# Query scores in four steps over two PSUM banks, selector products in two row groups, and two key buffers, in a decoder layer

## The chip, the cores and the metric

The kernel runs on one core of one Trainium2 chip. The metric is device microseconds of one execution. Three executions of the kernel before gave a median of 556.03 us.

## What is computed

A post-norm decoder layer on 4096 tokens (64 sequences of 64, 128 channels): an RWKV block (time mixing, then channel mixing), cross-attention with 16 heads of 8, and a quantised gated FFN, each with a residual and a layer norm behind it. The change is in the cross-attention:

```python
wq = (q @ wq_w.T + wq_b).reshape(b, t, H, DH)
wk = (k @ wk_w.T + wk_b).reshape(b, t, H, DH)
wv = (v @ wv_w.T + wv_b).reshape(b, t, H, DH)
scores = jnp.einsum('bthd,bshd->bhts', wq, wk) / jnp.sqrt(jnp.float32(DH))
probs = jax.nn.softmax(scores, axis=-1)
attn = jnp.einsum('bhts,bshd->bthd', probs, wv)
x = _layernorm(x + attn.reshape(b, t, d) @ wo_w.T + wo_b)
```

The softmax subtracts each row's own largest score; the kernel finds it in a pass of its own.

## The kernel before

The tokens go through in eight chunks of 512 (8 sequences, 4 tiles of 128 tokens). The layer is cut into stages, and one `turn(n, k, m, following)` works on three chunks at once: chunk `n` in the time mixing, `k = n - 1` in the channel mixing and the projections of the attention, `m = n - 2` in the attention itself. Each engine has its own `turn`, an order written out by hand, and the engines meet at semaphores. There are two turns without a chunk in the attention, six full ones (n = 3 to 8), one without a new chunk (attention of chunk 7) and a last one with the attention of chunk 8 alone. The FFN of all chunks follows, since its quantisation needs the largest values over all tokens.

The attention of a chunk goes in two passes. In the first, `scores_by_query(m, u)` on TensorE (line 631, eight calls, u = 0 to 7) multiplies the queries of two sequences, in bf16 (`q_bf`), with the keys spread block by block (`Kbd`, written by eight DMAs of SyncE). A step takes one tile of 128 tokens (`t`) and one half of the heads (`half`): 64 of the 128 rows hold the channels of a half. Its two matmuls (64x64 stationary, 512 columns) fill one whole bank, `ST[half]`, one sequence on each half of the partitions. `maximum_score(m, u)` on VectorE (line 1454) reduces that bank, 128 partitions by 8 heads by 64 keys, to eight negated maxima in `nm`. Step u waits for maximum u - 2, as the two banks alternate:

```python
if u >= 2:
    pe.wait_ge(s.nmax, 8 * m + (u - 9))
t, half = divmod(u, 2)
```

`maxima(m)` transposes `nm` (line 646), and ACT copies the result to `nmT`, 16 rows (line 949). In the second pass `scores(m, pair)` (line 653) computes the scores again with the keys on the partitions, eight matmuls of 64x64 by 256 columns in f32 (keys `kT`, queries spread in `Qbd`), and then adds the negated maximum of each query and head by 16 selector products: `selT`, 128x128 in bf16 with ones in the row of a head, times 64 columns of `nmT`. ACT's `probabilities` (line 847) takes the exponential of both banks. Four pairs of sequences make a chunk; `values` and `sums` follow.

The order of the work around it: on TensorE (line 705) the eight steps stand between `normed2` and `normed1` (transposes), `context_key`, `hidden2` 0 and 1 (two of four products of the channel mixing) and `key` (the key of the time mixing); then come `hidden2` 2 and 3, `maxima`, `receptance` and the first `scores`. On VectorE (line 1479) the eight maxima stand between `mix_k2`, `mix_k` and `mix_r2` (line 1334, inputs of products of the same turn); behind the last one come `mix_r`, `mix_v`, the statistics of the next chunk and the scans of the recurrence. The last step of VectorE's turn is `largest(m)` (line 1476), the largest value of the finished chunk, which waits for ACT's normalisation (`norm3`, tile `x3_all`, shown as x_all). So it stands right in front of the next turn's first maximum. `mix_k2` and `mix_r2` wait for POOL's `difference2` (line 1174).

ACT's `context_key` (line 917) writes the key of chunk k to `key_next`, POOL's `narrow_key` makes the bf16 copy `k_bf`, and at the end of the turn ACT's `keep_key` (line 921) copies `key_next` to `kT`, when the scores of the chunk before are done:

```python
def keep_key(n):
    act.wait_ge(s.key_next, n)
    after_last(act, s.st_psum, n, 4)
    f(kT, key_next, ACT.Identity).then_inc(s.kT, 1)
```

All matmuls are issued by one helper (line 487), all ACT work by another (line 815).

Of the kernel before, what the change touches and what calls it, by code (L numbers as in the profile page):

```python
# [63 lines left out]
class Semaphores:  # L64

    def __init__(self, new):
# [79 lines left out]
        self.kT = new("kT")  # L146
# [69 lines left out]
def decoder_layer(nc, x, ctx_in, par, att_w, f_kw, f_rw, f_vw, xatt_w, xo_b, w_gate, w_up, w_down, out):  # L216
# [8 lines left out]
    with ExitStack() as stack:  # L225
# [96 lines left out]
        ctx_tok, key_next, dT = (own() for _ in range(3))  # L322
# [7 lines left out]
        leadT, numT, denT, erT, x2_tok, s2x, x1T, qT, ctxT, kT, oT = (own() for _ in range(11))  # L330
# [94 lines left out]
        def _(sp):  # L425
# [28 lines left out]
            def spread(n, at):  # L454
                after_last(sp, s.sa_psum, n, 8)
# [29 lines left out]
        def _(pe):  # L485
# [145 lines left out]
            def scores_by_query(m, u):  # L631

                if u == 0:
                    pe.wait_ge(s.kbd_in, 16 * HR * m)
                    pe.wait_ge(s.q_bf, m)
                    after_last(pe, s.probs, m, 4)
                if u >= 2:
                    pe.wait_ge(s.nmax, 8 * m + (u - 9))
                t, half = divmod(u, 2)
                for q in range(2):  # L640
                    seq = 2 * t + q
                    last = mm(ST[half][T * q:T * (q + 1), :], q_bf[ROWS[half], T * seq:T * (seq + 1)],
                              Kbd[ROWS[half], :, T * seq:T * (seq + 1)])
                last.then_inc(s.sa_psum, 1)

            def maxima(m):
                after_last(pe, s.yb, m)
                pe.wait_ge(s.nmax, 8 * m)
                for t in range(NT):
                    last = pe.transpose(DEN.bitcast(BF16)[0:H, P * t:P * (t + 1)], nm[:, t, :], identb[:, :])  # L650
                last.then_inc(s.nmT_psum, 1)

            def scores(m, pair):

                if pair == 0:
                    pe.wait_ge(s.nmax, 8 * m)
                    pe.wait_ge(s.nmT, m)
                    pe.wait_ge(s.kT, m)
# [3 lines left out]
                for q in range(2):  # L662
                    now = slice(T * (2 * pair + q), T * (2 * pair + q + 1))
                    for hp in range(2):
                        for half in range(2):
                            mm(ST[half][T * hp:T * (hp + 1), N // 2 * q:N // 2 * (q + 1)], kT[ROWS[half], now],
                               Qbd[ROWS[half], hp:HR:2, now], q == 0, False)
# [37 lines left out]
            def turn(n, k, m, following):  # L705
# [4 lines left out]
                run(scores_by_query, m, 1)  # L710
                run(scores_by_query, m, 2)
                run(normed1, n)
                run(scores_by_query, m, 3)
                run(context_key, k)
                run(scores_by_query, m, 4)
                run(hidden2, k, 0)
                run(scores_by_query, m, 5)
                run(hidden2, k, 1)
# [941 lines left out]
```

## Time and profile before

| what | us |
|---|---|
| three runs: median (lowest to highest) | 556.03 (550.19 to 560.33) |
| the profiled execution, and its span from first to last instruction | 547.44, 545.5 |
| TensorE busy | 380.3 (70%) |
| VectorE busy | 358.7 (66%) |
| ACT busy | 307.2 (56%) |
| POOL busy | 179.9 (33%) |

The mean granted clock of TensorE was 0.847 of 2.4 GHz. The six full turns lie between some 83 us and 320 us of the span, the last turn ends at about 396, and the rest is the FFN. Times in rows are microseconds from the start of the span; a line `x4` joins four like instructions, and the duration is that from the first one's start to the last one's end. A bracket behind a row names the idle time of the engine just before it and what ended it. A matmul in f32 is two records in the trace, one in bf16 a single one.

### The profile page before, as it was taken

The page shows a single profiled execution, that of the slowest core. Times are in us where ns is not written, and L with a number is a line of the kernel's source. Part 1 is how long each engine was busy: PE and PEld are TensorE (multiplying, and loading weights), DVE is VectorE, ACT ScalarE, POOL GpSimd, SP SyncE. Part 2 cuts the span into 40 slices and gives each one's busy share as a digit, 9 for nine tenths or more (in the row PEclk, how much of TensorE's full clock was granted, in tenths as well). Part 3 has the DMA queues.
Part 4 walks back from the last instruction along what each step waited for, and adds up shares of the span by engine and source line. Part 5 has one row for each costly group of instructions (what it writes and reads, how often), then busy time and mean ns, then how long its engine had stood idle before and what let it go on. Part 6 is the DMA issues. An engine that isn't in the chain of part 4 may idle for free.

```text
span 545.5 us, 9069 instructions
## 1 busy us (share of the span) xinstructions
PE 380.3 (70%) x3481; PEld 224.1 (41%) x3481; DVE 358.7 (66%) x720; ACT 307.2 (56%) x436; POOL 179.9 (33%) x296
## 2 busy tenths in 40 slices
PE   1524849988979979979979979867399860100683
PEld 0212533662653743743643735634244320000583
DVE  5266943975957957958957752340356699799484
ACT  2142743864865774765755656343276996394462
POOL 5036073064273371381371260220100233000097
PEclk9956975998998997998988988978779896555698
DMA  2600010010010010010010100000000000000023
GB/s 85 214 1 0 1 29 20 1 32 19 2 31 19 2 40 11 4 42 8 7 45 2 31 20 11 1 20 2 0 1 1 0 0 1 0 0 0 0 60 96
DMA packets 17253, 11.72 MB, mean 21 GB/s; under 512 B 2862, under 2 KB 15163, under 8 KB 17211
## 3 DMA queue, kind: packets, MB, share of 16 engines
q1 hardware_dynamic: 17210, 11.16, 6.9%
q8 instruction: 27, 0.44, 0.4%
q14 instruction: 16, 0.12, 0.1%
HBM read 5.91 MB, written 2.10 MB: 15 GB/s over the span
## 4 chain that ended last, share of the span: by engine, by line
PE 37%; DVE 29%; ACT 15%; POOL 8%; issue 5%; SPq 2%; DMA 2%; POOLq 0%; DVEq 0%; ACTq 0%
PE ps L487 34%; DVE mx L1570 6%; ACT arena L815 4%; ACT x3T_all L815 4%; POOL rr L1133 3%; DVE arena L1576 3%; DVE lnst L1306 2%; ACT work L815 2%; ACT x_all L815 2%; DVE nm L1457 2%; DVE trio L1356 2%; DMA x_all<-in_x 2%; PE ps L542 2%; POOL n2t L1145 2%; ACT trio L815 1%
## 5 line engine op out<-in xcount | busy, mean ns | idle before, releaser
L815 ACT ACTIVATE arena<-ps 128x512 f32<-128x512 f32 (+4 forms) x129 | 95.9, 749 | 84.1 <-PE ps L487 78.1
L487 PE MATMUL ps<-x3T_all,wT 128*128 128x512 f32 x160 | 85.7, 674 | 8.0 <-ACT arena L815 4.9
L1130 POOL TENSOR_TENSOR ve<-mv,power_c 128x4 f32<-128x4 f32 x40 | 10.1, 253 | 192.8 <-DVE mv L1312 192.8
L1457 DVE TENSOR_REDUCE nm<-ps 128x8 bf16<-128x512 f32 x64 | 42.8, 688 | 36.9 <-PE ps L487 35.8
L815 ACT ACTIVATE work<-arena,qi 128x1536 int16<-128x1536 f32 x32 | 48.6, 1563 | 24.9 <-DVE qi L1558 14.3
L1570 DVE TENSOR_REDUCE mx<-arena 128x1 f32<-128x1536 f32 x32 | 55.3, 1746 | 11.1 <-ACT arena L815 11.1
L487 PEld LDWEIGHTS ps<-x3T_all,wT 128*128 128x128 f32 x160 | 31.2, 211 | 46.5 <-issue 33.1
L1133 POOL TENSOR_TENSOR rr<-ve,power_c 128x4 f32<-128x4 f32 x40 | 42.7, 1067 | 0.0
L487 PE MATMUL ps<-diag,ones_sq 128*128 128x128 f32 x10 | 3.4, 440 | 55.3 <-DVE diag L1536 55.3
L487 PE MATMUL ps<-arena,q_bf 64*64 64x512 bf16 x128 | 29.7, 484 | 16.1 <-issue 8.5
L487 PE MATMUL ps<-arena,work 64*64 64x256 f32 x512 | 35.9, 397 | 5.5 <-ACT arena L815 4.0
L1159 POOL TENSOR_TENSOR trio<-arena 128x512 f32<-128x512 f32 x8 | 10.7, 1341 | 75.0 <-DVE arena L1352 75.0
L487 PE MATMUL ps<-arena 128*32 128x64 f32 (+1 forms) x1152 | 34.3, 264 | 1.5 <-ACT arena L815 1.5
L487 PE MATMUL ps<-wT,arena 128*128 128x128 f32 x256 | 30.6, 278 | 0.0
L487 PE MATMUL ps<-mixed,wT 128*128 128x512 f32 x48 | 28.2, 680 | 2.9 <-DVE mixed L1334 2.9
L487 PE MATMUL ps<-work,wT 128*128 128x512 f32 x32 | 25.8, 899 | 6.2 <-ACT work L815 6.2
L487 PEld LDWEIGHTS ps<-arena,q_bf 64*64 64x64 bf16 x128 | 7.2, 111 | 55.2 <-DVE nm L1457 34.5
L487 PEld LDWEIGHTS ps<-wT,arena 128*128 128x128 f32 x256 | 29.2, 192 | 0.8 <-ACT arena L815 0.8
L487 PEld LDWEIGHTS ps<-arena 128*32 128x32 f32 x1152 | 21.2, 109 | 12.6 <-issue 9.2
L487 PE MATMUL ps<-wT,trio 128*128 128x128 f32 x160 | 22.2, 293 | 5.6 <-DVE trio L1415 4.3
L487 PEld LDWEIGHTS ps<-diag,ones_sq 128*128 128x128 f32 x10 | 2.4, 293 | 57.2 <-DVE diag L1536 56.7
L487 PEld LDWEIGHTS ps<-arena,work 64*64 64x64 f32 x512 | 16.9, 135 | 21.7 <-ACT arena L815 10.4
(148 smaller groups left out, 794.3 us busy)
## 6 DMA issues: line engine op xcount, KB each, us to landing
work<-in_ctx SPq DMA_DIRECT2D x8, 256.0 KB, 3.0
arena<-work SPq DMA_DIRECT2D x64, 32.0 KB, 1.8
arena<-k_bf SPq DMA_DIRECT2D x64, 16.0 KB, 1.9
out_dram<-x_tok SPq DMA_DIRECT2D x4, 256.0 KB, 2.3
out_dram<-n2t SPq DMA_DIRECT2D x4, 256.0 KB, 2.3
x_all<-in_x SPq DMA_DIRECT2D x1, 256.0 KB, 2.8
arena<-in_L_attn_f_kw SPq DMA_DIRECT2D x1, 256.0 KB, 2.9
arena<-in_L_attn_f_vw SPq DMA_DIRECT2D x1, 256.0 KB, 3.0
```

The costliest lines, as they stand in the source:

```text
L487: return pe.matmul(o, lhsT, rhs, start=start, stop=stop, skip_group_check=True)
L542: last = pe.transpose(bank[:, P * t:P * (t + 1)], src[:, P * t:P * (t + 1)], ident[:, :])
L815: return nc.scalar.activation(o, i, func, bias=bias, scale=scale)
L1130: g.tensor_tensor(ve[:, at, :], mv[:, at, :, 1], power_c[:, 2:3].broadcast_to(each), ALU.add).then_inc(L.root, 1)
L1133: g.tensor_tensor(rr[:, at, :], ve[:, at, :], power_c[:, 1:2].broadcast_to(each), ALU.pow).then_inc(L.root, 1)
L1145: last = g.tensor_scalar(toks(dst)[:, t, :], toks(src)[:, t, :], negm[:, at, t:t + 1], rr[:, at, t:t + 1], ALU.add, ALU.mult)
L1159: g.tensor_tensor(seqs(argB), steps(kpad), steps(p2p), ALU.subtract).then_inc(s.argb, 1)
L1306: last = v.bn_stats(lnst[:, at, t, :], tile_of(t))
L1356: v.scalar_tensor_tensor(out=seqs(argA), in0=before(p2p), scalar=wcol[:, 1:2], in1=steps(p2p), op0=ALU.add, op1=ALU.subtract).then_inc(s.a ...
L1457: v.tensor_reduce(nm[:, t, 8 * half:8 * (half + 1)], ST[half].rearrange("p (h t) -> p h t", t=T), AX.X, ALU.max, negate=True).then_inc(s.n ...
L1570: v.tensor_reduce(mx[:, k, n - 1:n], hidden_of(buf, n), AX.X, ALU.max, apply_absolute_value=True).then_inc(done, 1)
L1576: v.tensor_tensor(hidden_of(G, n), s16[b], hidden_of(q16, n), ALU.mult).then_inc(s.gs, 1)
```

## The change

The eight steps become four. A step takes one tile and both halves: four matmuls of 64x64, one in each quarter of the array, which fill both banks. One maximum reduces both banks together. Step t waits for maximum t - 1. `nm` gets 40 columns per tile, of which the heads of the first half use 0 to 7 and those of the second 32 to 39 (the others are zeroed once), so that after the transposes the maxima of the halves lie in two groups of 32 rows; `selT` and `nmT` are used in these groups, and the selector products alternate between them and between the banks. ACT writes the key to one of two buffers, and `keep_key` goes.

```diff
-        leadT, ..., qT, ctxT, kT, oT = (own() for _ in range(11))
+        leadT, ..., qT, ctxT, oT = (own() for _ in range(10))
+        kT = [own() for _ in range(2)]
-        selT = sb("selT", [P, H, T], BF16)
-        nm = sb("nm", [P, NT, H], BF16)
+        selT = sb("selT", [P, HR, T], BF16)
+        GROUP = 32
+        MROWS = GROUP + HR
+        nm = sb("nm", [P, NT, MROWS], BF16)
...
-            def scores_by_query(m, u):
-
-                if u == 0:
+            def scores_by_query(m, t):
+
+                if t == 0:
                     pe.wait_ge(s.kbd_in, 16 * HR * m)
                     pe.wait_ge(s.q_bf, m)
                     after_last(pe, s.probs, m, 4)
-                if u >= 2:
-                    pe.wait_ge(s.nmax, 8 * m + (u - 9))
-                t, half = divmod(u, 2)
+                if t >= 1:
+                    pe.wait_ge(s.nmax, 4 * m + (t - 4))
                 for q in range(2):
                     seq = 2 * t + q
-                    last = mm(ST[half][T * q:T * (q + 1), :], q_bf[ROWS[half], T * seq:T * (seq + 1)],
-                              Kbd[ROWS[half], :, T * seq:T * (seq + 1)])
+                    for half in range(2):
+                        last = mm(ST[half][T * q:T * (q + 1), :], q_bf[ROWS[half], T * seq:T * (seq + 1)],
+                                  Kbd[ROWS[half], :, T * seq:T * (seq + 1)])
                 last.then_inc(s.sa_psum, 1)
...
-                    for j in range(NPAIR):
-                        half, jj = divmod(j, NPAIR // 2)
+                    for jj in range(NPAIR // 2):
                         at = N // 2 * q + T * jj
-                        last = mm(ST[half][:, at:at + T], selT[:, 2 * j:2 * j + 2, :].rearrange("p a t -> p (a t)"),
-                                  nmT[:, now], False, True)
+                        for half in range(2):
+                            group = slice(GROUP * half, GROUP * (half + 1))
+                            last = mm(ST[half][:, at:at + T],
+                                      selT[group, 2 * jj:2 * jj + 2, :].rearrange("p a t -> p (a t)"),
+                                      nmT[group, now], False, True)
...
             def context_key(n):
                 act.wait_ge(s.kp_psum, n)
-                f(key_next, RC, ACT.Identity, bias=col(BK)).then_inc(s.key_next, 1)
-
-            def keep_key(n):
-                act.wait_ge(s.key_next, n)
-                after_last(act, s.st_psum, n, 4)
-                f(kT, key_next, ACT.Identity).then_inc(s.kT, 1)
+                after_last(act, s.k_bf, n)
+                if n > 2:
+                    act.wait_ge(s.st_psum, 4 * (n - 2))
+                f(kT[n % 2], RC, ACT.Identity, bias=col(BK)).then_inc(s.key_next, 1)
...
-            def maximum_score(m, u):
-                t, half = divmod(u, 2)
-                dve.wait_ge(s.sa_psum, 8 * m + (u - 7))
-                v.tensor_reduce(nm[:, t, 8 * half:8 * (half + 1)], ST[half].rearrange("p (h t) -> p h t", t=T),
-                                AX.X, ALU.max, negate=True).then_inc(s.nmax, 1)
+            def maximum_score(m, t):
+                dve.wait_ge(s.sa_psum, 4 * m + (t - 3))
+                v.tensor_reduce(nm[:, t, :].rearrange("p (g r) -> p g r", r=HR)[:, 0:MROWS // HR:GROUP // HR, :],
+                                ps[:, 6:8, :].rearrange("p g (h t) -> p g h t", t=T), AX.X, ALU.max,
+                                negate=True).then_inc(s.nmax, 1)
```

The orders of TensorE and VectorE are written anew. TensorE in a full turn before, from the second and third step (four matmuls `arena,q_bf`) to `hidden2` 2 and 3; `ident,n1t` is `normed1`, `work,wT` is `context_key`, `x3T_all,wT` are the products `hidden2`, and `mixed,wT` is `key`:

```order
L487 MATMUL ps<-arena,q_bf 64x512 x4
L542 MATMUL ps<-ident,n1t 128x128 x4
L487 MATMUL ps<-arena,q_bf 64x512 x2
L487 MATMUL ps<-work,wT 128x512
L487 MATMUL ps<-arena,q_bf 64x512 x2
L487 MATMUL ps<-x3T_all,wT 128x512
L487 MATMUL ps<-arena,q_bf 64x512 x2
L487 MATMUL ps<-x3T_all,wT 128x512
L487 MATMUL ps<-arena,q_bf 64x512 x2
L487 MATMUL ps<-mixed,wT 128x512
L487 MATMUL ps<-arena,q_bf 64x512 x2
L487 MATMUL ps<-x3T_all,wT 128x512 x2
```

The same place with the change, from the second step on:

```order
L489 MATMUL ps<-arena,q_bf 64x512 x4
L544 MATMUL ps<-ident,n1t 128x128 x4
L489 MATMUL ps<-work,wT 128x512
L489 MATMUL ps<-arena,q_bf 64x512 x4
L489 MATMUL ps<-x3T_all,wT 128x512 x2
L489 MATMUL ps<-arena,q_bf 64x512 x4
L489 MATMUL ps<-mixed,wT 128x512
L489 MATMUL ps<-x3T_all,wT 128x512 x2
```

The steps in front of `context_key`, between the two hidden products and behind `key` are gone; `key` has moved behind the last step.

VectorE in a full turn before, from the first maximum (`nm<-ps`) to `mix_r` and `mix_v` (`mixed` x2); the other `x3T_all` and `mixed` rows are `mix_k2`, `mix_k` and `mix_r2`:

```order
L1457 TENSOR_REDUCE nm<-ps 128x8 x3
L1334 SCALAR_TENSOR_TENSOR x3T_all<-x3T_all,par_c,arena 128x512
L1457 TENSOR_REDUCE nm<-ps 128x8 x2
L1334 SCALAR_TENSOR_TENSOR mixed<-work,par_c,arena 128x512
L1457 TENSOR_REDUCE nm<-ps 128x8 x2
L1334 SCALAR_TENSOR_TENSOR x3T_all<-x3T_all,par_c,arena 128x512
L1457 TENSOR_REDUCE nm<-ps 128x8
L1334 SCALAR_TENSOR_TENSOR mixed<-work,par_c,arena 128x512 x2
```

With the change:

```order
L1457 TENSOR_REDUCE nm<-ps 128x2x8
L1335 SCALAR_TENSOR_TENSOR x3T_all<-x3T_all,par_c,arena 128x512
L1457 TENSOR_REDUCE nm<-ps 128x2x8
L1335 SCALAR_TENSOR_TENSOR mixed<-work,par_c,arena 128x512
L1457 TENSOR_REDUCE nm<-ps 128x2x8
L1335 SCALAR_TENSOR_TENSOR x3T_all<-x3T_all,par_c,arena 128x512
L1457 TENSOR_REDUCE nm<-ps 128x2x8
L1335 SCALAR_TENSOR_TENSOR mixed<-work,par_c,arena 128x512 x2
```

One maximum stands in front of each mix; three of them stood in front of the first one before.

## Rows read from the trace of the kernel before

**Rows 1.** Chain that ended last: starts of four turns (start, duration, what).

```profile
163.03 1.66 ACT x_all L815 x4
...
201.63 1.66 ACT x_all L815 x4
...
241.55 1.66 ACT x_all L815 x4
...
319.76 1.66 ACT x_all L815 x4
```

**Rows 2.** The same chain inside the turn that starts at 201.63.

```profile
204.00 0.61 DVE nm L1457
...
206.33 8.06 PE ps L487 x18
214.41 0.69 DVE nm L1457
215.11 1.32 DVE mixed L1334 x2
...
229.35 5.08 PE ps L487 x72
```

**Rows 3.** Timeline of TensorE in that turn (start, duration, line, operation, count, idle before).

```profile
204.65 0.64 PE L487 MATMUL ps<-arena,q_bf 64*64 64x512 bf16 x2 [1.04 <-DVE nm L1457]
...
208.83 0.63 PE L487 MATMUL ps<-arena,q_bf 64*64 64x512 bf16 x2
209.39 1.87 PE L487 MATMUL ps<-x3T_all,wT 128*128 128x512 f32 x2
...
212.58 0.40 PE L487 MATMUL ps<-arena,q_bf 64*64 64x512 bf16 x2
212.91 1.12 PE L487 MATMUL ps<-mixed,wT 128*128 128x512 f32 x2
213.97 0.40 PE L487 MATMUL ps<-arena,q_bf 64*64 64x512 bf16 x2
...
216.22 0.39 PE L650 MATMUL ps<-identb,nm 128*16 128x128 bf16 x4
...
217.59 1.09 PE L487 MATMUL ps<-arena,work 64*64 64x256 f32 x16
218.62 0.64 PE L487 MATMUL ps<-arena,selT 128*128 128x64 bf16 x16
219.09 1.14 PE L487 MATMUL ps<-wT,x3T_all 128*128 128x128 f32 x8
```

**Rows 4.** Costliest groups (line, operation, count, busy, mean ns of one, idle before).

```profile
L1457 DVE TENSOR_REDUCE nm<-ps 128x8 bf16<-128x512 f32 x64 | 42.8, 688 | 36.9 <-PE ps L487 35.8
...
L1570 DVE TENSOR_REDUCE mx<-arena 128x1 f32<-128x1536 f32 x32 | 55.3, 1746 | 11.1 <-ACT arena L815 11.1
```

**Rows 5.** Timelines of POOL, TensorE, ACT and VectorE: work beside the changed steps.

```profile
204.61 1.03 POOL L1174 TENSOR_TENSOR x3T_all<-arena 128x512 f32<-128x512 f32 x1
...
220.07 1.02 PE L487 MATMUL ps<-mixed,wT 128*128 128x512 f32 x2
...
200.47 0.69 ACT L815 ACTIVATE work<-ps,par_c 128x512 f32<-128x512 f32 x1 [0.76 <-PE ps L487]
...
222.38 0.68 DVE L1376 TENSOR_TENSOR arena<-arena,ps 128x512 f32<-128x512 f32 x1
```

**Rows 6.** Timelines of VectorE and TensorE in the last turn.

```profile
360.86 5.56 DVE L1457 TENSOR_REDUCE nm<-ps 128x8 bf16<-128x512 f32 x8 [1.33 <-PE ps L487]
...
366.56 0.59 PE L650 MATMUL ps<-identb,nm 128*16 128x128 bf16 x4 [0.88 <-DVE nm L1457]
```

**Rows 7.** Stretches: length, busy time of PE, PEld, DVE, ACT, POOL, granted clock, DMA share, GB/s.

```profile
166.60:169.60 3.00, 3.00 (x8) 1.00 (x6) 1.94 (x3) 0.78 (x1) 1.48 (x2) 0.50 0.11 33
...
205.20:210.40 5.20, 5.20 (x13) 1.96 (x12) 2.94 (x5) 1.47 (x2) 1.48 (x2) 0.50 0.06 19
211.60:216.00 4.40, 4.40 (x12) 1.41 (x12) 3.63 (x6) 2.02 (x4) 0.00 (x0) 1.00 0.01 4
```

More of the change, by code:

```diff
@@ L145, in __init__ @@
         self.key_next = new("key_next")
-        self.kT = new("kT")
         self.k_bf = new("k_bf")
@@ L321, in decoder_layer @@
         wpad, aap, bbp = (own(NP) for _ in range(3))
-        ctx_tok, key_next, dT = (own() for _ in range(3))
+        ctx_tok, dT = (own() for _ in range(2))
         n1t = alone("n1t"); n2t = alone("n2t"); x1_tok = alone("x1_tok"); x1c = alone("x1c")
@@ L329, in decoder_layer @@
         argA, argB, zT = (trio[:, k, :] for k in range(3))
-        leadT, numT, denT, erT, x2_tok, s2x, x1T, qT, ctxT, kT, oT = (own() for _ in range(11))
+        leadT, numT, denT, erT, x2_tok, s2x, x1T, qT, ctxT, oT = (own() for _ in range(10))
+        kT = [own() for _ in range(2)]
         q_bf = alone("q_bf", N, BF16); k_bf = alone("k_bf", N, BF16); nmT = tile(N, BF16)
-        selT = sb("selT", [P, H, T], BF16)
-        nm = sb("nm", [P, NT, H], BF16)
+        selT = sb("selT", [P, HR, T], BF16)
+        GROUP = 32
+        MROWS = GROUP + HR
+        nm = sb("nm", [P, NT, MROWS], BF16)
         ones2 = carve(64).rearrange("p (j n) -> p j n", j=2)
@@ L647, in maxima @@
                 after_last(pe, s.yb, m)
-                pe.wait_ge(s.nmax, 8 * m)
+                pe.wait_ge(s.nmax, 4 * m)
                 for t in range(NT):
-                    last = pe.transpose(DEN.bitcast(BF16)[0:H, P * t:P * (t + 1)], nm[:, t, :], identb[:, :])
+                    last = pe.transpose(DEN.bitcast(BF16)[0:MROWS, P * t:P * (t + 1)], nm[:, t, :], identb[:, :])
                 last.then_inc(s.nmT_psum, 1)
@@ L655, in scores @@
                 if pair == 0:
-                    pe.wait_ge(s.nmax, 8 * m)
+                    pe.wait_ge(s.nmax, 4 * m)
                     pe.wait_ge(s.nmT, m)
-                    pe.wait_ge(s.kT, m)
+                    pe.wait_ge(s.key_next, m)
                     pe.wait_ge(s.qbd_in, 16 * HR * m)
@@ L665, in scores @@
                         for half in range(2):
-                            mm(ST[half][T * hp:T * (hp + 1), N // 2 * q:N // 2 * (q + 1)], kT[ROWS[half], now],
+                            mm(ST[half][T * hp:T * (hp + 1), N // 2 * q:N // 2 * (q + 1)], kT[m % 2][ROWS[half], now],
                                Qbd[ROWS[half], hp:HR:2, now], q == 0, False)
@@ L710, in turn @@
                 run(scores_by_query, m, 1)
+                run(normed1, n)
+                run(context_key, k)
                 run(scores_by_query, m, 2)
-                run(normed1, n)
+                run(hidden2, k, 0)
+                run(hidden2, k, 1)
                 run(scores_by_query, m, 3)
[L714 to L718, printed above, removed]
-                run(scores_by_query, m, 6)
                 run(key, n)
-                run(scores_by_query, m, 7)
                 run(hidden2, k, 2)
@@ L950, in maxima @@
                 act.wait_ge(s.nmT_psum, m)
-                f(nmT[0:H, :], DEN.bitcast(BF16)[0:H, 0:N], ACT.Identity).then_inc(s.nmT, 1)
+                f(nmT[0:MROWS, :], DEN.bitcast(BF16)[0:MROWS, 0:N], ACT.Identity).then_inc(s.nmT, 1)
             def reciprocal3(m):
@@ L1003, in turn @@
                 run(transposed_x1, k)
-                run(keep_key, k)
                 run(query, k)
@@ L1255, in _ @@
             v.memset(nmT, 0.0)
+            v.memset(nm[:, :, :], 0.0)
             v.memset(bvb, 0.0)
@@ L1269, in _ @@
             dve.wait_ge(s.consts_set, 2)
-            v.tensor_copy(selT[:, :, :], identb[:, 0:H].unsqueeze(2).broadcast_to([P, H, T])).then_inc(s.consts_set, 1)
+            for half in range(2):
+                group = slice(GROUP * half, GROUP * (half + 1))
+                last = v.tensor_copy(selT[group, :, :], identb[group, GROUP * half:GROUP * half + HR].unsqueeze(2).broadcast_to([GROUP, HR, T]))
+            last.then_inc(s.consts_set, 1)
             v.memset(Vbd, 0.0).then_inc(s.vbd_zero, 1)
@@ L1481, in turn @@
                 run(maximum_score, m, 0)
+                run(mix_k2, k)
                 run(maximum_score, m, 1)
+                run(mix_k, n)
                 run(maximum_score, m, 2)
-                run(mix_k2, k)
+                run(mix_r2, k)
                 run(maximum_score, m, 3)
-                run(maximum_score, m, 4)
-                run(mix_k, n)
-                run(maximum_score, m, 5)
-                run(maximum_score, m, 6)
-                run(mix_r2, k)
-                run(maximum_score, m, 7)
                 run(mix_r, n)
```

4 lines of the change are left out of this document (2 added, 2 removed).

## The prediction

> **What bounds the kernel now.** I read the chain that ended last first, then the timelines of TensorE and VectorE in one full turn, then the mean of one maximum, the last turn, and the granted clock by stretches. The profiled execution took 547.44 us around a span of 545.5; the three runs have a median of 556.03, 1.6% above it, so the sum below is made against 547.44 and its difference put on the median.
>
> Six turns hold three chunks at once. They are the part the change touches. The reader should see in [rows 1] that a turn begins with the ACT normalisation of block 3 and repeats every 38.6 to 39.9 us: 201.63 - 163.03 = 38.60, 241.55 - 201.63 = 39.92, and (319.76 - 163.03) / 4 = 39.18 on average. In [rows 2], the turn from 201.63, the chain goes to VectorE's first maximum (204.00, behind the largest value of the chunk before), then to TensorE for 8 us from 206.33, back to VectorE at 214.41 for the last maximum, through `mix_r` and `mix_v` (215.11) and the rest of VectorE's and ACT's recurrence work, and comes back to TensorE only at 229.35. So two times decide a turn: when TensorE may start its second batch of query scores, and when VectorE is done with the last maximum. TensorE is hardly idle between: it waited 1.04 us for the first maximum at 204.65 [rows 3] and is dense from there to the transposes of the maxima at 216.22.
>
> **The change part by part.** First the new maximum, 128x1024 over two banks, which no row has. One of 512 takes 688 ns in the mean and the one of 1536 takes 1746 [rows 4], so 1024 more elements cost 1.06 us and 512 more 0.53: 1.22 us. The ends are 0.69 (both banks at once) and 1.38 (twice the small one); I take 1.22, on the line between the two rows. Eight of 0.69 become four of 1.22, 5.5 against 4.9 us of VectorE, but the first now ends 0.53 us later, and with it the wait of TensorE at 204.65.
>
> The new step of four 64x64 matmuls has no row either. A pair of today costs from 212.58 to 212.91, 0.33 us, at the full clock, and from 208.83 to 209.39, 0.56 us, at half [rows 3]. The ends for four are one pair's time (0.33), if all four run side by side, and two pairs' (0.66). The nearest row is the batch of scores at 217.59: 16 records of 256 columns in the same four positions, in the same order of halves, in 1.03 us to 218.62. The key product takes 1.06 us for 2 records of 512 on the whole array (212.91 to 213.97), so 0.27 for one of 256; sixteen in a row would be 4.2 us, and 1.03 is a quarter. So four positions do run together, and I take 0.33 (0.56 at half clock).
>
> Between TensorE's wait and the last maximum stand six pairs today, three at half clock (durations of 0.63 or 0.64) and three at full (0.40): 3 x 0.56 + 3 x 0.33 = 2.67. Three steps remain, two at half clock: 2 x 0.56 + 0.33 = 1.45. That saves 1.22. The key product is moved behind the last step, 1.06 us more off the way to the last maximum; nothing waits for the key there, since VectorE has `mix_r`, `mix_v` and four statistics before its scan. Today it ends at 206.33 + 8.06 = 214.39 [rows 2]. The last step so ends at 214.39 + 0.53 - 1.22 - 1.06 = 212.64. The maximum then takes 1.22, and `mix_r` starts at about 213.9 instead of 215.11: 1.2 us earlier in each full turn. TensorE itself is 1.22 - 0.53 = 0.7 us earlier at the transposes of the maxima.
>
> What is late next? VectorE gains 0.5 us on TensorE. Its product with the value waits for the value product; that ends at 220.07 + 1.02 = 221.09 and VectorE reads it at 222.38 [rows 5], 1.3 us later, so 0.5 is covered. `mix_k2` now stands in front of the second maximum and waits for POOL's difference, which ends at 204.61 + 1.03 = 205.64 [rows 5]; the first maximum ends at 205.14, so VectorE idles 0.5 and the second maximum ends near 207.6. TensorE has the transposes and the context key product between, over 2 us at half clock, so the third step doesn't wait; at full clock this cover shrinks to about 1.7 us against 1.9 of `mix_k2` and maximum, and would cost 0.2 to 0.3. Between the third and last step lie two hidden products, 2.1 us at full clock, over one mix and one maximum: no wait. I take 1.2 for each of six turns: -7.2.
>
> The turn without a new chunk (from 319.76) has no `mix_r` chain; TensorE leads it and saves two pairs at half clock and one at full, less the later start: 0.56 + 0.56 + 0.33 - 0.53 = 0.9. That is -0.9.
>
> The last turn has no other work to put between steps. Its eight maxima overlap the pairs and take 5.56 us from 360.86 [rows 6], and the transposes of the maxima start at 366.56. Now steps and maxima alternate: 4 x 1.22 + 3 x 0.64 (a pair at half clock from start to end, [rows 3], plus some 0.05 of handing over) = 7.0. That is +1.5.
>
> By the Trainium skill, "TensorEngine Tiling (Array Packing)", section Performance Considerations, tiling speeds up TensorE but not the evacuation of PSUM. That speaks against the change, and [rows 6] agree: where only scores and maxima are left, four side by side gain nothing, as the maxima set the 5.56 us.
>
> The selector products keep their number, 16 from 218.62 to 219.09, 0.47 us [rows 3]. With 32 rows in two row groups the ends are 0.24 (two side by side) and some 0.57; I take 0.37, near the row. In full turns one group of four is on the path, the one after the chain returns at 229.35; in the turn without a new chunk about three, in the last four: 13 x -0.1 = -1.3, between -3 and +1.3.
>
> By the skill's page "TensorE: Matmul & The Clock Gate", section LDWEIGHTS, loading a stationary block takes time by its columns and not its rows, so 32 rows would save nothing and the sum would lose 1.3; its part 3 lets a load overlap a running matmul where the row groups differ, which would give up to the 3. No row of before tells which wins.
>
> The key kept in two buffers drops one ACT copy a turn. ACT waits 0.76 us for TensorE right behind it, before the query at 200.47 [rows 5], so its 0.6 us is worth nothing. The wider transposes, the 40-row copy and the set-up of the new tiles change partitions, not lengths: nothing.
>
> Sum: -7.2 - 0.9 + 1.5 - 1.3 = -7.9, so 539.5 for an execution like the profiled one, and 548 on the median.
>
> **The rivals.** *Four do not run together (slower).* If the new steps take two pairs' time, full turns save only the moved key: 214.39 + 0.53 - 1.06 + 1.22 = 215.1, nothing gained at `mix_r`; the turn without a new chunk loses 0.5, the last 1.5 + 3 x 0.56 = 3.2: +3.7, 560. It decides from a step of 0.6 us at full clock. For it: no row has bf16 operands at 512 columns in four positions. Against it: the score batch above.
>
> *TensorE's clock.* Each turn the clock goes from 2.4 to 1.2 GHz after TensorE's idle pieces before and after the first pair: 0.50 granted at 166.6 to 169.6 and 205.2 to 210.4, and 1.00 again from 211.6 [rows 7]. The turn with the shorter low stretch took 38.60, the one with the longer 39.92: 1.3 us. The wait before the second step grows from 1.04 to 1.57, which speaks for long stretches in all six; half of the four turns of [rows 1] have the short one (their sum is two of 38.6 and two of 39.6 to 39.9), so three of six would grow by 1.3: +4, 552. If all are short instead, the three others shrink by 1.3: -4, 544, and with selectors two by two 1.7 less, 542, over 2% faster.
>
> *TensorE keeps the pace.* If the covered waits are closer than the timelines show, VectorE's lead is lost and a full turn gains TensorE's 0.7: -4.2 - 0.9 + 1.5 - 1.3 = -4.9, 551. Against it: the 1.3 us of cover; for it, ACT's exponentials between the score batches, which move with TensorE.
>
> **How the numbers follow.** Forecast (545 to 551 by itself) 0.47; longer clock stretches 0.13, 552; TensorE's pace 0.12, 551; short stretches and quick selectors 0.2, 542; four not together 0.08, 560. The runs of before lie between 550.19 and 560.33, 1.8%, so about 2% can be told from no change: below 545 is faster, above 567 slower. The fast case and the forecast's lower edge give 0.25 for faster, the slow rival with a long clock 0.06 for slower, 0.69 for within. The range of 540 to 558 leaves out the slow rival and the end of the fast one.
>
> **What would show it.** In the profile after: maxima of 1.2 us, four of them per turn; a step of four no longer than 0.45 us at full clock (0.65 would be the slow rival); `mix_r` 9.9 us after the first maximum starts, against 215.11 - 204.00 = 11.1 today; turns of about 37.9; eight maxima's place in the last turn taken by four over 7 us; the selectors' 0.47. Turns of 39 or more with these durations in place, or no step shorter than two pairs, would prove me wrong.

## The result, and the profile after

The changed kernel takes 537.95 us (median of four runs, 537.09 to 539.95), the kernel before 555.65 (the three runs above and one more, 550.19 to 560.33). The ratio is 0.972, 95% interval 0.964 to 0.980: faster by 2.8%. The forecast was 548 with a range of 540 to 558, so the time lies under the range, and the gain is over twice the one forecast. The ratios leave out executions more than 1.5% above the quickest of a kernel, which for the kernel before are part of its ordinary spread of over 2%, so medians and ends stand beside them. All 49 executions of the kernel before on record have a median of 554.2 (547.40 to 561.13); against that the gain is 16 us.

Profiled execution against profiled execution the gain is only 547.44 - 537.49 = 9.95, close to the 7.9 of the sum. The miss is between the profiled execution of before and its median. The page of the kernel after, with its span, its granted clock and the group of the maxima:

```profile
span 535.7 us, 9031 instructions
...
PEclk9955875998998999979979979957689895555698
...
L1457 DVE TENSOR_REDUCE nm<-ps 128x16 bf16<-128x1024 f32 x32 | 39.0, 1220 | 19.5 <-PE ps L489 19.5
```

The wide maximum takes 1220 ns, as estimated from [rows 4]. The chain of the kernel after has the turns' starts, to be read against [rows 1]:

```profile
121.83 1.66 ACT x_all L815 x4
...
158.89 1.66 ACT x_all L815 x4
...
195.97 1.66 ACT x_all L815 x4
...
232.35 1.66 ACT x_all L815 x4
...
308.21 1.66 ACT x_all L815 x4
...
343.48 1.65 ACT x_all L815 x4
```

Four turns from 158.89 to 308.21 take 37.33 each; it was 39.18. The turn from 195.97 takes 36.38, the one before it 37.08. The chain inside the turn from 195.97, the counterpart of [rows 2]:

```profile
198.33 1.14 DVE nm L1457
...
199.52 0.41 PE ps L489 x4
...
206.16 1.32 DVE mixed L1335 x2
...
220.40 4.85 PE ps L489 x72
```

From the first maximum to `mix_r` it is 206.16 - 198.33 = 7.8 us, where it was 11.1 and 9.9 had been forecast. The two turns ran at different clocks, though: the one before had 5.2 us at 0.50 [rows 7], this one none. With the clock held in both (below), the same stretch is 8.3 before (200.26 to 208.52) and 7.8 after. TensorE's timeline of that turn, beside [rows 3]:

```profile
199.52 0.41 PE L489 MATMUL ps<-arena,q_bf 64*64 64x512 bf16 x4 [1.91 <-DVE nm L1457]
...
201.96 0.41 PE L489 MATMUL ps<-arena,q_bf 64*64 64x512 bf16 x4 [0.58 <-DVE nm L1457]
...
204.42 0.41 PE L489 MATMUL ps<-arena,q_bf 64*64 64x512 bf16 x4
204.76 1.13 PE L489 MATMUL ps<-mixed,wT 128*128 128x512 f32 x2
...
209.95 0.41 PE L489 MATMUL ps<-arena,selT 32*128 32x64 bf16 x16
210.28 1.16 PE L489 MATMUL ps<-wT,x3T_all 128*128 128x128 f32 x8
```

A step of four costs 204.76 - 204.42 = 0.34 us, what a pair cost: the four do run side by side. Sixteen selectors cost 0.33 instead of 0.47. The wait before the second step has grown to 1.91, and there is a new one of 0.58 before the third, which the forecast had hidden behind the context key product. The first consists of the old wait, the 0.53 by which the wide maximum is longer, and the 0.34 of the second pair, which no longer runs in front of it: 1.04 + 0.53 + 0.34 = 1.91. The forecast's 1.57 left the pair out. The second comes from VectorE, which waits for POOL's two differences in front of the mixes that now precede the second and third maximum; the first of these waits delays the second maximum, and with it the third step.

```profile
200.01 0.75 DVE L1335 SCALAR_TENSOR_TENSOR x3T_all<-x3T_all,par_c,arena 128x512 f32<-128x512 f32 x1 [0.55 <-POOL x3T_all L1171]
...
202.48 0.75 DVE L1335 SCALAR_TENSOR_TENSOR mixed<-work,par_c,arena 128x512 f32<-128x512 f32 x1 [0.58 <-POOL work L1152]
```

Now the granted clock (the column behind POOL) of whole turns. Kernel after, three full turns and the last one:

```profile
158.90:196.00 37.10, 32.05 (x390) 19.02 (x390) 28.40 (x61) 24.56 (x42) 17.01 (x30) 0.95 0.07 19
196.00:232.40 36.40, 30.58 (x390) 18.66 (x390) 28.31 (x61) 24.55 (x42) 17.02 (x30) 1.00 0.07 20
232.40:270.70 38.30, 33.31 (x390) 19.75 (x390) 28.39 (x61) 24.51 (x42) 16.96 (x30) 0.91 0.06 18
...
343.50:379.60 36.10, 20.05 (x315) 11.27 (x312) 8.22 (x15) 10.46 (x18) 3.27 (x6) 0.70 0.03 8
```

The kernel before, two full turns and the last one, the same view:

```profile
163.00:201.60 38.60, 34.58 (x390) 20.13 (x390) 28.85 (x65) 25.09 (x42) 17.05 (x30) 0.96 0.06 18
201.60:241.60 40.00, 35.88 (x390) 20.47 (x390) 28.95 (x65) 25.16 (x43) 17.14 (x30) 0.91 0.06 18
...
357.20:389.50 32.30, 19.65 (x314) 10.94 (x312) 8.49 (x19) 10.42 (x17) 3.26 (x6) 0.82 0.03 9
```

VectorE's busy time hardly differs between turns of one kernel; TensorE's, and the length, go with the clock. At 0.95 or 0.96 a turn went from 38.6 to 37.1; at 1.00 the kernel after needs 36.4, and the profiled kernel before has no such turn. The last turn went the other way: 36.1 for 32.3, partly at 0.70 for 0.82. In that turn four maxima of 1.23 us alternate with the steps, from 347.19 to the end of the fourth at 353.11 + 1.23 = 354.34:

```profile
347.19 1.23 DVE L1457 TENSOR_REDUCE nm<-ps 128x16 bf16<-128x1024 f32 x1 [1.34 <-PE ps L489]
...
353.11 1.23 DVE L1457 TENSOR_REDUCE nm<-ps 128x16 bf16<-128x1024 f32 x1 [0.75 <-PE ps L489]
```

That is 7.15 us against 5.56 [rows 6], the +1.5 forecast. The rest of the 3.8 goes with the lower clock, but is not shown by itself.

The profiles' difference by stages: 2.5 us up to the first start listed (124.36 before, 121.83 after), 9.0 in the five full turns to 308.21 (195.4 against 186.4), 2.1 in the turn without a new chunk (37.40 against 35.27), -3.8 in the last: 9.8 with what the FFN differs by, the difference of the spans.

### The profile page after: what moved, and what is told of

It reads as the page before. It is cut to its first block, busy times and chain, and to the rows that moved or that the text cites. A ratio compares the mean times of both kernels' runs of the same rounds, so it can differ in the third digit from the quotient of the medians.

```text
span 535.7 us, 9031 instructions
## 1 busy us (share of the span) xinstructions
PE 361.6 (68%) x3481; PEld 218.6 (41%) x3481; DVE 355.9 (66%) x690; ACT 302.5 (56%) x428; POOL 179.4 (33%) x296
## 4 chain that ended last, share of the span: by engine, by line
PE 33%; DVE 32%; ACT 15%; POOL 9%; issue 5%; SPq 3%; DMA 2%; POOLq 0%; DVEq 0%; ACTq 0%
PE ps L489 31%; DVE mx L1567 7%; ACT arena L815 5%; ACT x3T_all L815 4%; DVE nm L1457 4%; POOL rr L1130 3%; DVE arena L1573 3%; DVE lnst L1307 3%; ACT work L815 2%; ACT x_all L815 2%; DVE trio L1357 2%; DMA x_all<-in_x 2%; POOL n2t L1142 2%; PE ps L544 2%; POOL x_tok L1142 1%
## 5 line engine op out<-in xcount | busy, mean ns | idle before, releaser
L489 PE MATMUL ps<-x3T_all,wT 128*128 128x512 f32 x160 | 83.4, 668 | 7.7 <-ACT arena L815 4.9
L1567 DVE TENSOR_REDUCE mx<-arena 128x1 f32<-128x1536 f32 x32 | 55.3, 1746 | 11.1 <-ACT arena L815 11.1
L489 PEld LDWEIGHTS ps<-x3T_all,wT 128*128 128x128 f32 x160 | 33.2, 217 | 52.0 <-issue 37.4
L1457 DVE TENSOR_REDUCE nm<-ps 128x16 bf16<-128x1024 f32 x32 | 39.0, 1220 | 19.5 <-PE ps L489 19.5
L489 PE MATMUL ps<-arena,work 64*64 64x256 f32 x512 | 38.1, 416 | 6.4 <-ACT arena L815 4.6
L489 PE MATMUL ps<-arena 128*32 128x64 f32 (+1 forms) x1152 | 35.1, 269 | 1.5 <-ACT arena L815 1.5
L489 PE MATMUL ps<-arena,q_bf 64*64 64x512 bf16 x128 | 16.2, 496 | 25.1 <-DVE nm L1457 16.5
L489 PE MATMUL ps<-work,wT 128*128 128x512 f32 x32 | 24.2, 848 | 6.2 <-ACT work L815 6.2
L489 PEld LDWEIGHTS ps<-arena,work 64*64 64x64 f32 x512 | 17.7, 142 | 23.3 <-ACT arena L815 11.0
L1464 DVE TENSOR_TENSOR work<-ps,x3T_all 128x512 f32<-128x512 f32 x8 | 5.5, 692 | 32.0 <-ACT x3T_all L815 32.0
```

The lines of the kernel that those rows point to most:

```text
L489: return pe.matmul(o, lhsT, rhs, start=start, stop=stop, skip_group_check=True)
L1457: v.tensor_reduce(nm[:, t, :].rearrange("p (g r) -> p g r", r=HR)[:, 0:MROWS // HR:GROUP // HR, :], ps[:, 6:8, :].rearrange("p g (h t) -> ...
L1567: v.tensor_reduce(mx[:, k, n - 1:n], hidden_of(buf, n), AX.X, ALU.max, apply_absolute_value=True).then_inc(done, 1)
```

## The experiments

Theory A: executions of the kernel before differ by how long TensorE's clock is low in its full turns; the profiled one was a quick one, and the change makes the kernel lose less to the clock. The rivals: the extra time of the median lies elsewhere, or one part (the selectors, the four side by side) is worth far more than the sum says.

**The kernel before once more, no edit.**

> The kernel before, unchanged, profiled and timed once more. Theory A (the profiled execution of before was a quick one, and executions differ by how long TensorE's clock stays low in a turn): times between 547 and 560, and a profile whose full turns differ from 38.6 us where the granted clock is low for longer. Theory B (the extra 8 us of the median lie outside the six full turns, in the start or the FFN): full turns of 38.6 to 39.9 again, and the difference to 547 elsewhere.

558.71 us (558.17 to 560.04, four runs); other executions beside it had a median of 555.13 and ends of 547.40 and 560.49 (13). Three of its full turns:

```profile
126.70:166.80 40.10, 36.04 (x390) 20.46 (x390) 28.93 (x65) 25.14 (x43) 17.07 (x30) 0.91 0.06 18
166.80:208.60 41.80, 37.73 (x390) 20.64 (x390) 28.84 (x65) 25.16 (x43) 17.09 (x30) 0.88 0.06 17
...
248.70:290.40 41.70, 37.73 (x390) 20.60 (x390) 28.80 (x65) 25.11 (x42) 16.97 (x30) 0.88 0.06 17
```

The same program has turns of 40.1 at 0.91 and 41.8 at 0.88. VectorE, ACT and POOL are busy for the same time as in the 38.6 at 0.96; TensorE is busy 3.1 us longer, which is the length. The five full turns listed take 203.6 us, 195.4 in the first profile. The last turn starts at 366.13 and ends at 401.3, 35.1 at a clock of 0.73 instead of 32.3 at 0.82. Theory A holds: the profiled execution of before was the quick end.

**Without the selectors, and without the steps.** Each takes one part out of the change; what is left is otherwise as changed.

```diff
-                        for half in range(2):
-                            group = slice(GROUP * half, GROUP * (half + 1))
-                            last = mm(ST[half][:, at:at + T], selT[group, 2 * jj:2 * jj + 2, :]..., nmT[group, now], False, True)
+                        last = mm(ST[half][:, at:at + T], selT[:, 2 * j:2 * j + 2, :]..., nmT[:, now], False, True)
```

> The change without its selector part (16 products of 128 rows, as before). Theory A: a batch of selectors costs 0.47 us instead of 0.33 and 13 batches stand on the path, so 1.8 us over the changed kernel, 539.8. Rival: the selectors carry most of the gain that the forecast missed (8 us or more over it, 546 and up).

539.27 (537.86 to 539.45), 1.3 over the changed kernel: the size forecast, though the ends overlap. At the same clock of 0.95 its turns take 37.35, those of the changed kernel 37.07.

```diff
-                run(scores_by_query, m, 1)
-                run(normed1, n)
-                run(context_key, k)
-                run(scores_by_query, m, 2)
...
+                run(scores_by_query, m, 1)
+                run(scores_by_query, m, 2)
+                run(normed1, n)
+                run(scores_by_query, m, 3)
+                run(context_key, k)
+                run(scores_by_query, m, 4)
...
```

> The change with the eight steps, eight maxima and the order of before; selectors in two row groups and two key buffers kept. Theory A: 1.8 us under the kernel before, ratio 0.996 or so, and as wide a spread of its executions as the kernel before has. Rival (the selectors carry the gain): ratio under 0.985.

551.71 (546.93 to 559.87, ten runs) against 555.13 beside it, ratio 0.996 (0.990 to 1.001). So selectors and key buffers give little, the spread of before is back, and nearly all of the gain comes with the steps.

**The largest value behind the first maximum.**

```diff
                 run(maximum_score, m, 0)
+                if m is not None and m > 1:
+                    run(largest, m - 1)
                 run(mix_k2, k)
...
-                run(largest, m)
+                if n is None and k is None:
+                    run(largest, m)
```

> The changed kernel with the largest value of a chunk taken behind the first maximum of the next turn instead of in front of it. Theory A: the first maximum starts with the first step's end, 1.2 us earlier, TensorE's wait of 1.9 us before the second step shrinks to 0.7, and a full turn loses up to 1 us: 5 to 6 us under the changed kernel, 532. Rival: the second maximum then waits for POOL's difference behind mix_k2 anyway, and nothing comes of it (within 1.5 us).

535.06 (534.02 to 536.16), 2.9 under the changed kernel, half of what was expected. Its chain runs through POOL's difference (line 1171) in front of the first `mix_k2`, as the rival had it; at full clock a turn takes 36.1 against 36.4.

**What of the steps: the order, side by side, or the wide maximum.** First the new order with pairs and single-bank maxima, two for one:

```diff
-                run(scores_by_query, m, 1)
+                run(scores_by_query, m, 2)
+                run(scores_by_query, m, 3)
                 run(normed1, n)
                 run(context_key, k)
-                run(scores_by_query, m, 2)
+                run(scores_by_query, m, 4)
+                run(scores_by_query, m, 5)
...
```

> The changed kernel with its order of steps and mixes, its selectors and key buffers, but with the eight pairs and eight single-bank maxima of before, two of each where the change has one. Theory A (the shorter path of the last maximum, key behind it, is half of what the steps give; side by side the other half): between the kernel without the new steps (551.7) and the changed one, 545. Rival (all lies in the four matmuls side by side): 550 or more.

536.12 (534.78 to 536.44), ratio 0.974 (0.968 to 0.979) to the kernel before beside it: under both expectations, 1.8 under the changed kernel and 15.6 under the kernel without the steps. The 1.8 is the last turn, 33.8 in this profile and 36.1 in that of the changed kernel. So the order carries the whole gain; four matmuls side by side and the wide maximum together carry none. TensorE in a turn whose clock falls (1.44 and 0.87 us are long for these products):

```profile
201.05 1.44 PE L489 MATMUL ps<-work,wT 128*128 128x512 f32 x2
202.42 0.87 PE L489 MATMUL ps<-arena,q_bf 64*64 64x512 bf16 x4
203.22 2.83 PE L489 MATMUL ps<-x3T_all,wT 128*128 128x512 f32 x4
```

At low clock there is no idle time in front of the third batch; at full clock the changed kernel waits 0.58 there. In the new order part of TensorE's slow time goes into a wait that VectorE and POOL set anyway; in the old order TensorE is dense at that place [rows 3].

What a low stretch costs can be read from two turns of one kernel. The changed kernel in the turn from 158.89, at 0.95, to be read beside the one at 1.00 above:

```profile
162.44 0.41 PE L489 MATMUL ps<-arena,q_bf 64*64 64x512 bf16 x4 [1.91 <-DVE nm L1457]
...
163.27 1.63 PE L489 MATMUL ps<-work,wT 128*128 128x512 f32 x2
164.87 0.64 PE L489 MATMUL ps<-arena,q_bf 64*64 64x512 bf16 x4
165.44 2.72 PE L489 MATMUL ps<-x3T_all,wT 128*128 128x512 f32 x4
168.09 0.41 PE L489 MATMUL ps<-arena,q_bf 64*64 64x512 bf16 x4
```

From the second step to the last it is 5.65 us instead of 4.90 (199.52 to 204.42). TensorE's work takes 1.33 longer, the wait of 0.58 is gone, and the turn is 0.70 longer. The kernel without the steps has the old order, and one turn at 1.00 beside a slower one:

```profile
125.24:162.09 36.85, 32.34 (x390) 18.91 (x390) 28.76 (x65) 24.59 (x42) 17.06 (x30) 1.00 0.07 20
162.09:201.68 39.59, 35.09 (x390) 19.67 (x390) 28.93 (x65) 24.59 (x42) 17.05 (x30) 0.91 0.06 18
```

There the stretch from the third pair to the last grows from 6.47 (128.27 to 134.74) to 9.23 (165.11 to 174.34), and the turn by the same 2.7: nothing is hidden. At the same 0.91 the changed kernel's turn is only 1.9 longer (38.3 against 36.4).

Then four side by side with two maxima:

```diff
-                v.tensor_reduce(nm[:, t, :]..., ps[:, 6:8, :]..., AX.X, ALU.max, negate=True).then_inc(s.nmax, 1)
+                for half in range(2):
+                    v.tensor_reduce(nm[:, t, GROUP * half:GROUP * half + HR], ST[half]..., AX.X, ALU.max, negate=True).then_inc(s.nmax, 1)
```

> The changed kernel with four matmuls side by side in a step, but two maxima of one bank each behind it. Theory A (a maximum over two banks costs as much VectorE time as two in a row, 1.2 us): the changed kernel's time within 2 us, 538. Rival (the one wide maximum saves a fixed cost four times a turn): 3 us or more over it.

539.52 (537.64 to 540.79), 1.6 over: one wide maximum (1.22 us) is worth little more than two in a row (1.28), as expected.

**TensorE kept busy.** These kernels have products on TensorE whose result nobody reads, into the bank of the denominators while that is free:

```diff
+            def warm(m, count):
+                after_last(pe, s.yb, m)
+                for _ in range(count):
+                    mm(DEN[:, 0:P], wT[:, W_K, :], wT[:, W_V, :])
...
+                run(warm, m, 4)
                 run(scores_by_query, m, 0)
                 run(normed2, k)
                 run(scores_by_query, m, 1)
+                run(warm, m, 3)
                 run(scores_by_query, m, 2)
```

> The kernel before plus seven 128x128 f32 products a turn whose result nobody reads, four in TensorE's idle time before the first pair and three in that before the third. Theory A (the 13 us between executions of before, and 8 of the 17 us of the result, are low clock behind TensorE's idle time): the clock stays at 2.4 GHz in the full turns, these take about 37.5 to 38 us each in spite of the added work, the executions lie closer together, and the median falls to 543 or below. Rival (added work is only added work): the kernel before's median or more.

534.59 (533.98 to 536.77), ratio 0.972 (0.966 to 0.978): with seven more products a turn, and nothing else changed, the kernel before is as quick as the changed one, and its spread is down to 2.8 us. Two of its turns:

```profile
160.90:198.00 37.10, 34.85 (x406) 21.40 (x404) 28.73 (x65) 25.11 (x43) 17.05 (x30) 1.00 0.07 20
198.00:235.00 37.00, 34.74 (x405) 21.40 (x404) 28.73 (x65) 25.07 (x42) 16.94 (x30) 1.00 0.07 20
```

The clock is 1.00 in all full turns, which take 37.05 (160.93 to 197.97 to 235.02); in the last turn it is 0.82. The idle time of 1.04 before the third pair is 0.18, filled by the products (`wT` with `wT`):

```profile
199.88 0.94 PE L487 MATMUL ps<-wT 128*128 128x128 f32 x6
201.00 0.40 PE L487 MATMUL ps<-arena,q_bf 64*64 64x512 bf16 x2 [0.18 <-DVE nm L1464]
```

The same in the changed kernel, with four and six products:

```diff
+                run(warm, m, 4)
                 run(scores_by_query, m, 0)
                 run(normed2, k)
+                run(warm, m, 6)
                 run(scores_by_query, m, 1)
```

> The changed kernel plus ten such products a turn, four before the first step and six before the second. Theory A: low stretches of 3.4 to 6.8 us in five of its six full turns go, 1.3 us a turn, so 5 to 7 us under the changed kernel, 532. Rival (its turns do not hang on the clock any more): its time, or over it by the added work that does not fit, 538 to 541.

531.54 (530.15 to 532.17), 6.4 under the changed kernel. Then two kernels at held clock: first the changed order with the key in front of the last step again, and under it the changed order with pairs and single-bank maxima:

```diff
-                run(scores_by_query, m, 3)
                 run(key, n)
+                run(scores_by_query, m, 3)
```

```diff
-                run(scores_by_query, m, 1)
+                run(scores_by_query, m, 2)
+                run(scores_by_query, m, 3)
                 run(normed1, n)
...
```

> The changed kernel with the ten unread products a turn (531.5) and the time mixing's key back in front of the last step. With the clock held at 2.4 GHz this shows the path alone. Theory A (the key's 1.06 us is off the way to the last maximum): each of six full turns grows by 0.7 to 1.06, 4 to 6 us over, 536 to 538. Rival (the order matters only through the clock): within 1.5 us of 531.5.

> The order of the changed kernel with eight pairs and eight single-bank maxima (536.1), plus seven unread products a turn. Theory A (four side by side and one wide maximum give nothing where VectorE leads, and lose 1.5 to 2 us in the last turn): full turns within 0.3 us of the 36.38 of the changed kernel with unread products, and 1 to 2 us under its 531.5, 530. Rival (side by side gives its 1.2 us a turn once the clock is out of the way): full turns of 37 and more, 534.

535.38 (535.16 to 536.98) and 532.07 (531.79 to 532.57). ACT's rows that begin two neighbouring turns, for the changed kernel held busy, then for the key in front, then for pairs:

```profile
159.93 1.65 ACT L822 ACTIVATE x_all<-x3T_all,shift,rr 128x128 f32<-128x128 f32 x4 [0.47 <-POOL shift L1140]
...
196.30 1.65 ACT L822 ACTIVATE x_all<-x3T_all,shift,rr 128x128 f32<-128x128 f32 x4 [0.47 <-POOL shift L1140]
```

```profile
161.25 1.65 ACT L822 ACTIVATE x_all<-x3T_all,shift,rr 128x128 f32<-128x128 f32 x4 [0.47 <-POOL shift L1140]
...
198.25 1.65 ACT L822 ACTIVATE x_all<-x3T_all,shift,rr 128x128 f32<-128x128 f32 x4 [0.47 <-POOL shift L1140]
```

```profile
160.60 1.65 ACT L826 ACTIVATE x_all<-x3T_all,shift,rr 128x128 f32<-128x128 f32 x4 [0.47 <-POOL shift L1144]
...
197.18 1.65 ACT L826 ACTIVATE x_all<-x3T_all,shift,rr 128x128 f32<-128x128 f32 x4 [0.47 <-POOL shift L1144]
```

At full clock a turn takes 36.37, with the key in front 37.00, with pairs 36.58; the kernel before took 37.05. So the change is worth 0.67 us a turn on the path. Some 0.2 of it came with the selectors and key buffers (36.85 at 1.00 without the steps), 0.47 with the steps. In the new order the key's place is worth 0.62; side by side with the wide maximum is worth 0.2 and loses 1.35 in the last turn (35.67 against 34.32), which the products don't hold: its clock is 0.78 in both. The kernels with the key in front and with pairs ran on another chip than the first; like instructions take the same time there (a wide maximum 1220 ns against 1218).

**A version that joins the parts.** Pairs, single-bank maxima, the new order, the largest value later, and unread products; in the second kernel also in the last turn:

```diff
+                if k is None:
+                    run(warm, m, 2)
                 run(scores_by_query, m, 4)
...
+                if k is None:
+                    run(warm, m, 3)
                 run(scores, m, 1)
...
```

> The order of the changed kernel with pairs and single-bank maxima, the largest value behind the first two maxima, and five unread products a turn. Theory A (the gains of the parts add up: last turn without the wide maximum, largest value 0.9 a turn, clock held): 525, full turns of 35.5. Rival (the second wait, POOL's difference in front of mix_k2, takes the place of the largest value): 529 to 531.

> The same with two unread products in front of the steps and three in front of the score batches of the last turn, where the clock was low for 13 to 16 us. Theory A: the clock rises there, and the last turn of 34 us loses 2 to 4 us. Rival (there the maxima and exponentials set the pace, and TensorE's low clock hides behind them, or the added products are too few to raise it): within 1 us of the kernel without.

535.15 (533.36 to 535.86) and 531.63 (529.58 to 533.76). The first misses: three full turns take 36.23 at 1.00 instead of 35.5, and with one product after the first steps, where the kernel with pairs had three, the clock falls again in the later two, which take 37.7 and 37.4. The second shows the last turn at 31.9 us and a clock of 0.96, instead of 34.8 and 0.78; the low clock there was on the path.

**The key alone.** Both without unread products: the kernel before with the key behind the last pair, and the changed kernel with the key in front.

```diff
-                run(key, n)
                 run(scores_by_query, m, 7)
+                run(key, n)
```

> The kernel before with a single edit: the time mixing's key behind the last pair instead of in front of it. Theory A (the key's place carries path and clock part: a product that does not stand in front of the last maximum costs nothing when the clock is low): 541 to 544. Rival (only the path part, 0.6 us in each of six turns; the clock part comes from the new places of steps and mixes): 550 or more.

555.19 (544.73 to 560.68, ten runs) against 552.34 beside it, ratio 0.994 (0.988 to 1.001): nothing that can be told, in spite of the path part.

```diff
-                run(scores_by_query, m, 3)
                 run(key, n)
+                run(scores_by_query, m, 3)
```

> The changed kernel with a single edit: the key in front of the last step again. Theory A: the key's path part of 4 us and most of the clock part come back, 545 to 552. Rival (only the path part): 541 to 543.

542.82 (540.65 to 543.93), 4.9 over the changed kernel: the path part and a little more. The clock part therefore hangs little on the key. Most of it comes with the new places of the steps and mixes. Two turns of this kernel:

```profile
162.40:200.10 37.70, 31.91 (x390) 19.24 (x390) 28.40 (x61) 24.75 (x42) 16.98 (x30) 0.95 0.07 19
200.10:239.30 39.20, 33.42 (x390) 19.74 (x390) 28.39 (x61) 24.74 (x41) 16.97 (x30) 0.91 0.07 18
```

At the same 0.95 or 0.96 a turn of the kernel before takes 38.6, though at 1.00 the two orders take 37.0 and 37.05: the same low clock costs 0.7 us in one and 1.5 in the other.

**The joined version, held in every turn:** five products before the first pair, one after the first pairs, four before the fifth, and those of the last turn.

```diff
-                if k is None:
-                    run(warm, m, 2)
+                run(warm, m, 2 if k is None else 4)
                 run(scores_by_query, m, 4)
```

> The order of the changed kernel with pairs and single-bank maxima, the largest value later, and unread products in each of TensorE's three idle places of a full turn and in the last turn. Theory A: the clock stays high in all full turns, which take 36.2 us each, and the last one 32: 526. Rival (the added products in front of the third batch of pairs come late themselves): 531 or more.

528.71 (526.73 to 529.56), ratio 0.961 (0.956 to 0.966): the quickest found, 9.2 under the changed kernel and 2.7 over the 526 expected. One full turn and the last:

```profile
158.90:195.10 36.20, 33.47 (x413) 21.31 (x412) 28.56 (x65) 24.52 (x41) 17.34 (x30) 1.00 0.07 20
337.20:369.30 32.10, 21.68 (x356) 14.40 (x354) 8.19 (x19) 10.47 (x18) 3.26 (x6) 0.98 0.03 10
```

## Why the prediction was wrong

- *The step that failed is the last one of the sum:* "539.5 for an execution like the profiled one, and 548 on the median". It took the 8.6 us between profile and median as something both kernels carry. The second profile of before shows what it is: turns of 40.1 to 41.8 us at a lower clock instead of 38.6 to 39.9. The four executions of the changed kernel, within 3 us of each other, show no such part, so the 8.6 went with the rest. Its own profiled execution, 537.49, is 2 us under the 539.5.
- *That the profiles' 9.95 is near the 7.9 of the sum is in part luck.* The sum put the low clock at nothing. With the clock held, the five full turns listed take 185.0 us before and 181.4 after; without, 195.4 (first profile) or 203.6 (second) and 186.4. So low clock costs them 10.4 or 18.6 before and 5.0 after. Of the 9.0 between the profiles there, 3.6 are path, for which the forecast had 6.5 with the selectors, and 5.4 are clock.
- *The rival on TensorE's clock counted the wrong thing.* It asked how many turns have the long stretch, +4 or -4 at 1.3 us a turn, and read the longer wait, 1.91 now, for the +4. The profiled executions hardly differ in that: 0.96, 0.96, 0.91, 0.96, 0.91 before, 0.95, 0.95, 1.00, 0.91, 0.91 after. What fell is the price of a stretch, from 1.5 to 0.7 us at 0.95 or 0.96. With the clock held in the full turns the two kernels are 534.59 and 531.54, 3 us apart; without, 555.65 and 537.95, 17.7 apart. Some 15 of the 17.7 us (9 of 12, by the 550.16 of the runs beside the held ones) are thus what the kernels lose to the clock: 555.65 - 534.59 = 21 before (16 by the 550.16), 6.4 after. The added products have a cost of their own in the last turn (34.05 with them, 32.3 without, both at 0.82), so the 21 and the 6.4 are lower ends.
- *The 1.2 us a full turn* was mis-sized: 0.47 at full clock, and 0.67 with selectors and key buffers. The key's 1.06 measured 0.62. The 1.22 of saved pairs, less the two times 0.53 that the wider maximum costs, left 0.16, and side by side with the wide maximum measured 0.2. Against that stand new waits for POOL in front of `mix_k2` and `mix_k`: 0.58 before the third step, where the forecast had none at half clock and 0.2 to 0.3 at full. The turn without a new chunk, put at -0.9, gained 0.4 at held clock (34.24 against 33.81).
- *Right:* the wide maximum (1.22, measured 1.220), the step of four (0.33, measured 0.34), the selectors (0.37, measured 0.33; 1.3 us in all), and the last turn (+1.5; 7.15 instead of 5.56 for the maxima, and +1.35 between two kernels at a clock of 0.78). The last turn also agrees with the Trainium skill, "TensorEngine Tiling (Array Packing)", section Performance Considerations, by which tiling speeds up TensorE but not the emptying of PSUM. The ACT copy, put at nothing, was not tried by itself.
- *Open:* why slow executions, with turns at 0.88, were seen in the old order alone. The experiments place the gain in the moved steps and mixes, and not in the key, the selectors, the side by side or the wide maximum. That a low clock costs less there fits the wait that vanishes at low clock, seen in the turns above, but no run took that wait away by itself.

## What to carry to other kernels

Read the spread of the runs before setting a difference on their median: if the profiled execution lies at one end, find what the executions differ in (here the granted clock by turn, with all other engines' busy times equal), and ask whether the change alters that, or what it costs. Where TensorE has idle pieces of a microsecond between dense stretches, a few unread products in them are a cheap trial, and show what the clock costs. Count a matmul moved or packed only as far as no second wait, here POOL's difference, stands right behind the first.

## What the runs showed of the hardware

- TensorE's clock fell to 1.2 GHz in turns in which it was busy for 90% (34.6 of 38.6 us), after idle pieces of 1.4 and 1.0 us, and by different lengths in executions of one program: turns of 38.6, 40.1 and 41.8 (at 0.96, 0.91 and 0.88). The same 0.91 cost a turn 2.7 us in one order of work and 1.9 in the other. Seven unread products a turn, some 2 us of work, took 16 us off a kernel of 550.
- Sixteen selector products of 32 rows in two alternating row groups took 0.33 us instead of 0.47 with 128 rows, the loads of stationary blocks included; a single load hardly changed (93 ns instead of 98).
